# Causal attention of a four-block kernel: the stages of a pipeline step in another order on TensorE, ScalarE and VectorE, and the difference taken one step sooner

**Profiler page.** One profiled execution on the slowest core, in us unless ns is written; L12 is line 12 of the kernel. 1 busy time (PEld: TensorE's weight loads), 2 busy tenths in 40 slices (PEclk: granted clock), 3 DMA queues, 4 the chain that ended last, 5 costly groups with the idle time before them and its releaser, 6 DMA issues. The chain is left out here.

```text
span 1666.8 us, 29722 instructions
## 1 busy us (share of the span) xinstructions
PE 1395.6 (84%) x8304; PEld 1228.1 (74%) x8305; DVE 894.8 (54%) x2317; ACT 627.5 (38%) x1320; POOL 548.7 (33%) x914
## 2 busy tenths in 40 slices
PE   1698889995099989999999972898888996599998
PEld 1698878884078878888888852887777885488887
DVE  3577756764066542222222213477657664588787
ACT  0355434541034432223232312344434432444443
POOL 1465757775310021111111105666646521000000
PEclk7799978995599999999999995599989898799999
DMA  3212222221164331111111122112212111312110
GB/s 85 88 52 74 58 55 59 56 58 55 34 231 150 102 122 46 50 50 50 50 47 48 51 63 75 45 48 65 64 48 63 42 32 50 96 53 64 51 64 26
DMA packets 116345, 109.22 MB, mean 66 GB/s; under 512 B 30513, under 2 KB 104302, under 8 KB 116238
## 3 DMA queue, kind: packets, MB, share of 16 engines
q1 hardware_dynamic: 104301, 77.92, 15.8%
q0 software_dynamic: 11936, 30.07, 6.1%
HBM read 68.66 MB, written 38.97 MB: 65 GB/s over the span
## 5 line engine op out<-in xcount | busy, mean ns | idle before, releaser
L1316 POOL DMA_INDIRECT expert_x<-xn_scratch,expert_ids x72 | 68.1, 946 | 347.5 <-PE expert_x_ps L1358 150.5
L1403 PE MATMUL expert_y_ps<-expert_w,expert_gatedT 128*128 x576 | 136.3, 380 | 1.0 <-DVE expert_y L1557 1.0
L134 PE MATMUL expert_h_ps<-expert_w_hi,expert_xT 128*128 x288 | 120.4, 418 | 0.0
L2468 DVE SCALAR_TENSOR_TENSOR dense_acc<-dense_y_ps,kept_gates,dense_acc 128x256 f32<-128x256 f32 x256 | 106.3, 478 | 20.4 <-PE dense_y_ps L136 19.2
L1561 DVE TENSOR_TENSOR expert_xT<-expert_x_ps,expert_xT 128x256 fp32r<-128x256 f32 x72 | 30.6, 425 | 155.6 <-ACT expert_xT L1473 155.6
L136 PE MATMUL expert_h_ps<-expert_w_hi,expert_xT 128*128 x288 | 114.1, 396 | 0.0
L135 PE MATMUL expert_h_ps<-expert_w_lo,expert_xT 128*128 x288 | 113.4, 394 | 0.0
L1403 PEld LDWEIGHTS expert_y_ps<-expert_w,expert_gatedT 128*128 128x128 f32 x576 | 103.8, 190 | 12.5 <-issue 1.4
L1550 DVE TENSOR_TENSOR expert_gated<-expert_h_ps,expert_act_h 128x512 f32<-128x512 f32 x72 | 49.8, 692 | 116.1 <-PE expert_h_ps L136 116.1
L571 POOL TENSOR_TENSOR cross_shifted<-cross_masked,cross_rowmax 128x1232 f32<-128x1232 f32 x32 | 72.0, 2251 | 56.7 <-DVE cross_rowmax L930 56.6
L134 PE MATMUL expert_h_ps<-shared_xT,shared_w 128*128 128x512 f32 x128 | 51.1, 399 | 45.8 <-DVE shared_xT L1497 45.8
(11 more groups left out here) (300 smaller groups left out, 4346.1 us busy)
## 6 DMA issues: line engine op xcount, KB each, us to landing
y_scratch<-expert_y SPq DMA_DIRECT2D x72, 128.0 KB, 1.9
expert_w_lo<-in_L_ffn_ew POOLq DMA_DIRECT2D x16, 512.0 KB, 5.6
cross_x<-in_x SPq DMA_DIRECT2D x32, 128.0 KB, 2.2
cross_x_again<-in_x SPq DMA_DIRECT2D x32, 128.0 KB, 2.2
x_scratch<-cross_x SPq DMA_DIRECT2D x32, 128.0 KB, 1.7
xn_scratch<-cross_xn SPq DMA_DIRECT2D x32, 128.0 KB, 2.9
xn1T_scratch<-cross_xn1T SPq DMA_DIRECT2D x32, 128.0 KB
shared_xT<-xn1T_scratch SPq DMA_DIRECT2D x8, 512.0 KB, 3.8
```

Of the source, the lines that this page charges most:

```text
L134: pe.matmul(out, left[0], right[0], start=start, stop=False, skip_group_check=True)
L1316: pool.indirect_dma_start(out=x[:, i, :], out_offset=None, in_=k.xn[:, :], in_offset=bass.IndirectOffsetOnAxis(ap=ids[:, i:i + 1], axis=0) ...
L1403: mm = pe.matmul(y_ps[:, i, 0:D], gatedT[:, i, c * P:(c + 1) * P], w3[:, bass.ds(expert * W3 + c * D, D)], start=(c == 0), stop=(c == CH - 1))
L2468: ins = dve.scalar_tensor_tensor(out=acc[:, g, j, :], in0=y_ps[:, j, 0:D], scalar=k.gates[:, bass.ds(tile(t, j) * X + e, 1)], in1=so_far, ...
```

**Old kernel.**

- time, median of 3 runs: 1672.9 us (1668.23 to 1673.3)
- profiled execution: 1668.68 us, span 1666.8 us
- PE busy over the span: 1395.6 us, 84%
- PE weight loads: 1228.1 us, 74%
- DVE busy: 894.8 us, 54%
- ACT busy: 627.5 us, 38%
- POOL busy: 548.7 us, 33%
- first and last multiplication into the shared bank `causal_out_ps`: 1075.9 and 1407.5 us from the span's start

**Task.**

```python
def _L1_xattn_ref(hidden_states, memory_state, q_w, k_w, norm_w, gate_w, gate_b):
    normed = _rmsnorm(hidden_states, norm_w)
    v_pool = jnp.concatenate([normed, memory_state], axis=1)
    q = jnp.einsum('bsh,oh->bso', normed, q_w)
    k = jnp.einsum('bth,oh->bto', v_pool, k_w)
    logits = jnp.einsum('bsd,btd->bst', q, k) * scale
    logits = jnp.where(mask[None], logits, -jnp.inf)      # causal, and the whole memory
    attn = jax.nn.softmax(logits, axis=-1)
    h_tilde = jnp.einsum('bst,bth->bsh', attn, v_pool)
    alpha = jax.nn.sigmoid(jnp.einsum('bsh,oh->bso', hidden_states, gate_w) + gate_b)
    return (1.0 - alpha) * hidden_states + alpha * h_tilde

x = x + jnp.tanh(g_xattn[1]) * _L1_xattn_ref(_layernorm(x, axis=-1), ctx_1024, ...)
# the block behind it takes the gate logits of _layernorm(x) @ gate_W, top 2 of 8
```

**Patch.** Four lists change. The two users of `out_ps` change places within a step; on TensorE `attend` goes ahead of `queries` and `gate_logits` to the end; ScalarE's and VectorE's lists are put in another order; and `difference`, which reads what `attend` wrote, goes from lag 11 to lag 10, the step of its `attend`.

```diff
-        out_bank = Bank(NT, [("glogits", 14, q.glogits_ready), ("attend", 10, q.diff_ready)])
+        out_bank = Bank(NT, [("attend", 10, q.diff_ready), ("glogits", 14, q.glogits_ready)])
@@ tensor
             pipeline(pe, NT, DEPTH, POS,
-                     lambda at: run(at, (14, gate_logits), (6, gate), (5, turn_n), (6, queries),
-                                    (5, turn_h), (9, turn_probs), (13, turn_x3), (10, attend),
-                                    (7, score)))
+                     lambda at: run(at, (6, gate), (5, turn_n), (10, attend), (6, queries), (5, turn_h),
+                                    (9, turn_probs), (7, score), (13, turn_x3), (14, gate_logits)))
@@ scalar
-                     lambda at: run(at, (4, normalise), (4, square_h), (5, n_hi), (13, normalise_x3),
-                                    (14, exp_logits), (5, h_hi), (8, exponent), (9, copy_probsT),
-                                    (5, to_pool), (13, copy_x3), (7, tanh), (6, q_hi)))
+                     lambda at: run(at, (5, n_hi), (8, exponent), (4, normalise), (4, square_h), (7, tanh),
+                                    (6, q_hi), (5, h_hi), (9, copy_probsT), (5, to_pool),
+                                    (13, normalise_x3), (13, copy_x3), (14, exp_logits)))
@@ vector
-                     lambda at: run(at, (5, rms_norm), (11, difference), (6, add_gate_b), (5, n_lo),
-                                    (14, copy_glogits), (8, row_max), (5, h_lo), (2, combine),
-                                    (14, route), (6, q_lo)))
+                     lambda at: run(at, (5, rms_norm), (8, row_max), (6, add_gate_b), (5, n_lo),
+                                    (10, difference), (6, q_lo), (5, h_lo), (2, combine),
+                                    (14, copy_glogits), (14, route)))
```

**Predicted.** TensorE was taken to bound the causal block; 28 us of waits plus 10 of clock minus 6 of new waits gave 32 us saved, so 1641 us, between 1622 and 1662.

**Outcome.** The kernel now needs 0.86% less time.

| | before | after |
|---|---|---|
| time, median of 5 runs each | 1672.9 us (1666.48 to 1677.24) | 1656.6 us (1656.38 to 1659.66) |
| span of the profiled execution | 1666.8 us | 1654.3 us |
| from the first turn of the norms to the first product of the dense block | 1028.1 to 1435.0: 406.9 us | 1025.1 to 1424.1: 399.1 us |
| PE idle from the first turn to the last gate logits | 379.78 - 329.51 = 50.3 us | 372.59 - 325.56 = 47.0 us |

The ratio of the times is 0.9914, with a 95% interval from 0.9886 to 0.9941: faster by 16.3 us between the medians and by 14.4 us (0.86%) by the ratio, about half of the 32 us forecast. Measured once more beside other kernels, the ratio was 0.9922 (0.9899 to 0.9946), 1665.12 against 1649.44 us.

A forecast was written before the change was run, and what follows sets the result against it.

The forecast's parts named there:

- Three waits carry the sum, 36.6 us, of which 28 go.: PE, causal block: queries wait for z 16.6 us, gate logits for difference 10.7, x3's turn for hT 9.3; 28 go.
- I put 6 us on new waits.: DVE holds the low part of the queries behind the difference, ACT the exponent behind the norms' turn: 6 us against.
- The stalls give back about 10 us of clock.: PE stretches with stalls run at a lower clock; two or three such stretches give back about 10 us.
- Some 24 us of the idle time lie in the fill and the first steps.: Of PE's 57.5 us idle in the causal block, some 24 lie in the fill before the first turn and first steps.
- POOL's wait of 79.2 us ends.: POOL stands 79.2 us before the moments of x3; with the difference a step sooner this wait ends.
- The way to the other side, VectorE held by the difference,: On DVE the difference makes q_lo, h_lo and combine late for PE, 0.5 us net a step: about 1689 us.

**Why the time fell by 16 us and not by 32.**

The main cause of the gain: on PE, attend now stands between the gate and the queries, and the waits for z, for the difference and for the low part of hT are gone. The main cause of its being half as large as forecast: the routing, which turns the gate logits of four tiles into gates by some 3.5 us of small VectorE instructions, now lies at the boundary of two steps, directly ahead of the norm that PE needs as its second stage. With the routing left out of both kernels the same change is worth 28.0 us (1643.76 to 1615.79); with it, 15.7 on the same chip (1665.12 to 1649.44). Those 12.3 us are most of what is missing from the 32.

- **"Three waits carry the sum, 36.6 us, of which 28 go."** Right in kind, and too careful about these three. The queries' wait for z fell from 16.6 to 0.6 us, and the gate logits' wait for the difference and the turn's wait for hT left the list. With the queries put ahead of attend again and nothing else, the wait for z came back at 17.2 us and the kernel took 1727.7 us where the kernel before took 1664.1. One part of the gain is not attend's: up to the sixth turn of the norms, before the first attend, the changed kernel is 5.7 us ahead (43.3 to 37.6 us), and so is the one with the queries first (37.4). There two stalls of 2.99 and 2.46 us, for the queries' low part and for the exponent, had gone, which the three waits did not hold. And of the kernel before's four waits for the difference of over 1 us, three (2.11, 1.61 and 2.11 us) stood right behind a routing; with the routing left out they were gone, and the one of 2.68 us was 2.47.
- **"I put 6 us on new waits."** This is the step that failed. The waits for it were looked for where a stage waits on its own step (the low part of the queries, the exponent) and not where one step meets the next. Behind the start of the block, PE waits 29.6 us for the norms, where it waited 0.4 us before, 21.5 us of them in five stalls of 3.8 to 4.6 us right behind a routing, and 5.0 us for the normalised x3. PE's idle time in the block, first turn to last gate logits, fell by 3.2 us only, from 50.3 to 47.0. The diff moved PE's gate logits, from which the routing starts, from the head of PE's step to its end. In VectorE's list the routing moved only from the last place but one to the last, but it can now begin only when PE has finished its step. The prediction never mentions the routing.
- **"The stalls give back about 10 us of clock."** The mechanism is there: behind the stall of 2.68 us the granted clock of the kernel before was 0.50, from 1.00 ahead of it. The size was too high: over the block the same 1968 instructions took 325.6 us of PE in place of 329.5, 3.9 us less and not 10. Up to the tenth turn of the norms the work took 5.7 us less (69.95 to 64.27, clock 0.67 to 0.75), where the two stalls at the start had gone. From there to the last turn it took 3.0 us less (216.36 to 213.32), though the clock went from 0.93 to 0.91. In the drain, the steps behind the last turn, it took 4.8 us more (43.20 to 47.97), at 0.90 in place of 0.98. What the sum left out is the routing's share in the stalls, old and new: without the routing the clock of the middle was 0.98 in both orders, though a stall of 2.47 us for the difference was still there in the old one.
- **"Some 24 us of the idle time lie in the fill and the first steps."** Too much: in the first 85 us of the stretch PE idled 16.0 us (85.00 - 68.96). Nothing of the sum hung on it.
- **"POOL's wait of 79.2 us ends."** It fell to 31.1 us, but POOL's wait for the row maximum grew from 46.6 to 58.0, since VectorE's maximum now stands behind the routing too (4.59 us at the stall of 4.64). Nothing of the sum hung on it.
- **The way to the other side, VectorE held by the difference,** did not happen, but it is near: the kernel with the queries ahead of attend points to it. There attend comes later by the queries' length, 1.4 us at the higher clock and 2.6 at the lower, VectorE waits 138.1 us for it in place of 53.0, the chain behind it on VectorE follows, and 29 us of idle time and 44 us of slower matmuls are the bill.

Where in the block the time went, from turn to turn of the norms in the trace: to the 13th turn, before any routing, the change saved 12.3 us (115.2 to 102.9). From there to the last turn it saved 3.6 us (214.3 to 210.6), and in the drain, up to the dense block, it lost 8.1 us (77.4 to 85.5). Without the routing in both kernels all three are saved: 14.5 (117.0 to 102.5), 15.3 (197.8 to 182.5) and 1.8 us (78.9 to 77.1).

Moving the routing alone one step later in the new order gave a ratio of 0.9825 for 0.992 (1637.6 us, before 1664.1), and the five stalls became 14.3 us for 21.5. The same move in the old order cost 11.0 us. So a part of the loss is the place. That the rest is the routing's length, which VectorE has to fit under a short score, is argued and not shown. Why the routing costs the old order 21.4 us between the medians but 13.2 in the block was not settled; the single times of the kernel before range over 1653 to 1670 us on that chip. In the old order the first five routings also took longer, 4.1 to 4.8 us each against 3.4 to 3.7 in the new one, for the same instructions; that was not settled either.

What the traces show here and what the Trainium skill says agree in two places. The Trainium skill's page "VectorE: DVE Perf Modes", section "The TRN2 errata — SBUF-src ops pay a fixed extra latency per instruction", states that many small tiles each pay a fixed cost: here an operation on 32 numbers a partition took 0.18 to 0.35 us where one on 256 took 0.48. The Trainium skill's page "TensorE: Matmul & The Clock Gate", section "A second HAM failure mode: psum-queue depth-cycling", states that frequent short idle spells between groups of matmuls make the clock go back and forth: here the mean granted clock of the same stretch of instructions was 0.78, 0.87 and 0.92 where PE's idle time in it was 65.0, 36.0 and 21.0 us. The idle time alone does not fix the clock: the old order without the routing idled 37.8 us there, more than the 36.0, and ran at 0.89.

**What to carry to other kernels.**

When a pipeline's lists are put in another order, walk through the boundary as well: for the first two stages of each engine's step, write down what the other engines do at the end of the step before, the stages that run only every fourth tile included. When a stage moves in one engine's list, look up what the others can begin only behind it. A stage that is rare and long does not show in mean waits; find it by its own timeline, and price it in both orders before the sum is made. And charge a wait to the work that stood in the queue, not to the instruction that the wait names.

**What the runs showed of the hardware.**

- A stall costs clock beyond itself, and not a little. With the queries ahead of attend PE idled 29.0 us more and took 43.8 us longer for the same instructions, at a mean clock of 0.78 for 0.87 of 2.4 GHz. With the routing left out of the changed kernel it idled 15.0 us less and its work took 13.4 us less (277.59 to 264.18), at 0.92.
- Right behind the stall of 4.64 us the queries' matmuls took 0.41 us each (the first 0.67), where the same ones had taken 0.27 to 0.28 in the step before (the first 0.41). The granted clock of the two stretches, behind the stall and in the step before, is the lower level of 1.2 GHz and the full one:

```profile
1142.49:1147.10 4.61, 4.61 (x19) 4.25 (x19) 2.85 (x9) 2.51 (x9) 2.38 (x8) 0.50 0.00 0
```

```profile
1131.00:1135.00 4.00, 4.00 (x30) 3.84 (x29) 2.26 (x7) 1.42 (x6) 2.81 (x5) 1.00 0.13 38
```

- Single stalls well short of those above were followed by the lower clock too. In the kernel before, the granted clock was 1.00 from 1218.00 to 1219.70 us, ahead of the stall of 2.68 us, and 0.50 from 1222.46 to 1230.40, behind it. It was 1.00 from 1191.00 to 1193.50, ahead of one of 2.11 us, and 0.50 from 1200.00 to 1203.00, some 4 us behind it. Behind one of 1.61 us it was 1.00 (1249.45 to 1254.00).
- The same code ahead of the block ended between 1013.7 and 1028.1 us in eight profiles. Small differences between whole times of this kernel need more than one execution, and a part of the trace with fixed marks at either end is steadier: the block of the changed kernel measured 399.1 and 398.3 us in two profiles. Two kernels that run the same code up to the thirteenth turn, the kernel before with and without the routing, still differed by 1.8 us there (115.2 and 117.0).
